# Moving the odd-numbered reloads of a matmul loop from the GpSimd queue to the SyncE and ScalarE queues

### What does this kernel compute?

```python
def bitlinear(x, W, b):
    w_scale = jnp.clip(jnp.mean(jnp.abs(W)), EPS, None)
    Wq = _ste(W, jnp.clip(jnp.round(W / w_scale), -1.0, 1.0) * w_scale)
    x_scale = jnp.clip(jnp.max(jnp.abs(x), axis=-1, keepdims=True), EPS, None)
    xq = _ste(x, jnp.clip(jnp.round(x * (QB / x_scale)), -QB - 1.0, QB) * (x_scale / QB))
    return jnp.einsum('bnd,hd->bnh', xq, Wq) + b
h = bitlinear(x, W1, b1)              # (2048, 1024) -> (2048, 4096) on each core
h = jax.nn.gelu(h, approximate=False)
return bitlinear(h, W2, b2)           # (2048, 4096) -> (2048, 1024)
# and then x = x + gb * that
```

### What was edited?

The odd slabs' loads leave the GpSimd queue. Their activations go to ScalarE's queue and their weights to SyncE's; the even slabs stay where they were. Two of the four load semaphores are exchanged for others that the kernel had already, and the two that are no longer used are not allocated. Output stores stay on GpSimd.

```diff
-                "sMW", "sW1a", "sW1b", "sGRa", "sGRb", "sW2", ...
+                "sMW", "sW1a", "sW1b", "sW2", ...
...
             for kc in range(HC):
                 pp = kc % 4
-                srd = ["sRDa", "sGRa", "sW1a", "sGRb"][pp]
+                srd = ["sRDa", "sRDb", "sW1a", "sW1b"][pp]
...
-                heng = "sync" if kc % 2 == 0 else "gpsimd"
-                weng = "scalar" if kc % 2 == 0 else "gpsimd"
+                heng = "sync" if kc % 2 == 0 else "scalar"
+                weng = "scalar" if kc % 2 == 0 else "sync"
                 p.on(heng, lambda E, kc=kc, pp=pp: E.dma_start(
                     out=H1Q2[pp], in_=h1qsp[kc]), wait=wv, inc=(srd, 16),
                     dma=True)
                 p.on(weng, lambda E, kc=kc, pp=pp: E.dma_start(
                     out=W2R[pp], in_=w2qsp[kc]), wait=wv, inc=(srd, 16),
                     dma=True)
```

More of the change, by code:

```diff
@@ L241, in build_nc @@
     semnames = ["sBR", "sMD", "sM1", "sM2", "sM3", "sLXa", "sLXb", "sCN", "sWMa", "sWMb", "sLWa", "sLWb",
-                "sMW", "sW1a", "sW1b", "sGRa", "sGRb", "sW2", "sW2b", "sW2c", "sW2d", "sLWc", "sLWd", "sSP", "sSPa", "sSPb", "sRDa", "sRDb",
+                "sMW", "sW1a", "sW1b", "sW2", "sW2b", "sW2c", "sW2d", "sLWc", "sLWd", "sSP", "sSPa", "sSPb", "sRDa", "sRDb",
                 "sFINa", "sFINb", "sMM", "sDV", "sAC", "sPL",
```

### Where does the old version spend its time?

One profiled execution on the slowest core, in us unless ns is written; L12 is line 12 of the kernel. 1 busy time (PEld: TensorE's weight loads), 2 busy tenths in 40 slices (PEclk: granted clock), 3 DMA queues, 4 the chain that ended last, 5 costly groups with the idle time before them and its releaser, 6 DMA issues.

```text
span 2651.0 us, 14721 instructions; the slowest of 8 cores (2634.2 to 2651.0 us)
## 1 busy us (share of the span) xinstructions
PE 944.0 (36%) x3370; PEld 345.0 (13%) x3428; DVE 1412.6 (53%) x1180; ACT 528.9 (20%) x452; POOL 241.7 (9%) x276
## 2 busy tenths in 40 slices
PE   0783333565533010068777010010110111274554
PEld 0110001222210000023333000000000000121221
DVE  1000042434543568876666657999999999301101
ACT  0203322332334121122323002212212121000000
POOL 0000000100000000022222110000000000111111
PEclk9895566777766555579999555565655555597877
DMA  6865301010000000023221841121211211486674
GB/s 200 279 211 194 134 0 48 24 48 24 25 23 32 0 0 0 0 80 111 100 108 72 273 115 63 64 79 40 79 57 62 79 40 56 130 298 210 235 247 164
DMA packets 68774, 265.45 MB, mean 100 GB/s; under 512 B 7632, under 2 KB 8016, under 8 KB 61264
## 3 DMA queue, kind: packets, MB, share of 16 engines
q1 hardware_dynamic: 29984, 130.04, 14.4%
q0 software_dynamic: 29056, 104.87, 11.5%
q10 hardware_dynamic: 9648, 29.60, 3.2%
HBM read 214.15 MB, written 50.33 MB: 100 GB/s over the span
## 4 chain that ended last, share of the span: by engine, by line
DVE 48%; DMA 17%; PE 13%; ACT 10%; issue 8%; DVEq 2%; POOL 1%; ACTq 1%; SPq 0%; POOLq 0%
DVE X L100 20%; DVE Hh L100 12%; DVE SC L100 7%; PE PB L734 6%; DMA M<-w2qsp 4%; DMA SC<-w2T 3%; PE PB L1335 3%; ACT X L100 2%; DVE M L100 2%; DMA RB<-w2qsp 2%; ACT SC L100 2%; DMA SC<-xT 2%; ACT Hh L100 2%; DMA out_img<-SC 2%; DMA WSTG<-w2T 2%
## 5 line engine op out<-in xcount | busy, mean ns | idle before, releaser
L100 DVE TENSOR_TENSOR SC<-PB,BS 128x512 f32<-128x512 f32 x160 | 110.7, 692 | 338.6 <-PE PB L1335 267.5
L734 PE MATMUL PB<-Hh,WSB 128*128 128x512 bf16 x752 | 192.0, 419 | 189.9 <-POOLq L56 131.3
L100 DVE TENSOR_TENSOR X<-X 128x2048 bf16<-128x2048 bf16 (+1 forms) x120 | 206.8, 1723 | 15.5 <-DVE X L100 2.5
L1052 PE MATMUL PB<-Hh,W1Q 128*128 128x512 bf16 x501 | 125.4, 411 | 225.5 <-POOLq L56 194.1
L1292 PE MATMUL PB<-Hh,M 128*128 128x512 bf16 x125 | 45.0, 535 | 307.8 <-DVEq L56 307.4
L100 DVE TENSOR_SCALAR X<-X 128x2048 bf16<-128x2048 bf16 (+1 forms) x145 | 139.0, 959 | 24.2 <-DVE Hh L100 4.9
L1335 PE MATMUL PB<-X,M 128*128 128x512 bf16 x376 | 103.7, 425 | 130.4 <-DMA M<-w2qsp 129.9
L100 ACT ACTIVATE X<-X 128x4096 bf16<-128x4096 bf16 (+1 forms) x24 | 73.2, 3048 | 372.5 <-DVEq L56 371.4
L1292 PE MATMUL PB<-X,RB 128*128 128x512 bf16 x125 | 45.8, 541 | 281.4 <-DVEq L56 280.9
L100 ACT ACTIVATE X<-SC,CPF 128x512 bf16<-128x512 f32 x128 | 92.4, 722 | 217.0 <-DVEq L56 214.6
L1052 PE MATMUL PB<-Hh,RB 128*128 128x512 bf16 x502 | 123.3, 404 | 31.7 <-DVEq L56 31.1
(11 more groups left out here) (175 smaller groups left out, 1513.0 us busy)
## 6 DMA issues: line engine op xcount, KB each, us to landing
X<-h1qsp SPq DMA_DIRECT2D x48, 512.0 KB, 6.2
X<-h1qsp POOLq DMA_DIRECT2D x48, 512.0 KB, 5.3
SC<-w1T POOLq DMA_DIRECT2D x32, 512.0 KB, 6.0
WSTG<-w1T SPq DMA_DIRECT2D x32, 512.0 KB, 3.8
h1sp<-X POOLq DMA_DIRECT2D x32, 512.0 KB, 2.9
WSTG<-wmodT SPq DMA_DIRECT2D x6, 2048.0 KB, 9.6
SC<-wmodT SPq DMA_DIRECT2D x12, 1024.0 KB, 9.1
SC<-w2T SPq DMA_DIRECT2D x12, 1024.0 KB, 7.5
```

What stands on the lines that cost most here:

```text
L100: ins = f(*a, **k)
L734: E.matmul(PB[pp + gi][:, :], WSB[:, gi * 1024 + k * 128: gi * 1024 + (k + 1) * 128], ntile(Hh, k, j), start=(k == 0), stop=(k == KC - 1)),
L1052: E.matmul(PB[jp][:, :], w1q[hc % 4][:, k * 128:(k + 1) * 128], ntile(Hh, k, j), start=(k == 0), stop=(k == KC - 1)),
```

### How long did it take before?

| | |
|---|---|
| median of 2 runs | 2648.49 us (2646.86 to 2650.13) |
| the profiled execution: its own time | 2652.59 us |
| the profiled execution: its span | 2651.0 us, slowest of 8 cores (2634.2 to 2651.0) |
| busy over the span: PE, DVE, ACT, POOL | 36%, 53%, 20%, 9% |
| HBM traffic | 214.15 MB read, 50.33 MB written |
| groups 1 to 3 with their evacuations | about 2301 us to the end of the span |

### What was expected?

The prediction took transfers, not TensorE, to set the pace in the last three groups. From 2648 us it took 6 us for heads and 12 for the steady part, giving 2630; allowing for contention, 2633 us, range 2613 to 2652.

### What happened to the run time?

Run time went down by 0.73%.

The kernel after takes 2634.2 us (median of 17 runs, 2624.93 to 2648.28), the kernel before 2653.98 us in the same comparison (median of 16 runs, 2641.21 to 2667.78). The ratio is 0.9927, with a 95% interval from 0.9909 to 0.9945: faster by 0.7%, some 19 us. The forecast was 2633 us, range 2613 to 2652.

A forecast was written before the change was run, and what follows sets the result against it.

The forecast's parts named there:

- step on cheaper bytes: Steady part of the last three groups: bytes off GpSimd's queue cost less engine time; 4 us a group, 12 us.
- four buffers a round trip apart: Steady part: buffers with round trips of about 7 us also limit the rate; a reason to take half of 8 us.
- step on the head of each group: Start of the last three groups: second slab's loads no longer behind output stores; 2 us each, 6 us.
- rival of two queues keeping less in flight: Last three groups: rate falls from 288 to about 250 GB/s, some 13 us longer each, 2688 us; no separate chance.

### Why was the prediction right in its number and wrong in its reasons?

**The main cause of the outcome.** Each of the last three groups multiplies 32 slabs, 0 to 31; a slab's two halves are its activations and its weights. In the kernel before, GpSimd's queue carries both halves of every odd slab, one behind the other, and both have landed only 8.52 us after the slab's buffer came free. With the wait for the first matmul (it starts at 8.87) and some 1.7 us of the slab's own matmuls, a turn of the four buffers takes 10.5 us, and the 3.15 MB of four slabs need only 9.6 us at 329 GB/s. The DMA engines therefore run dry in places: 92.1% busy at 299 GB/s in slabs 4 to 27. The change makes them 99.3% busy at 329 GB/s, and slabs 4 to 31 of the three groups take 200.2 us and not 219.9, which is the whole gain. With eight buffers and GpSimd's queue as before, the engines were 99.5% busy at 331 GB/s, so it isn't that this queue moves bytes too slowly. Nor is it the amount of traffic on it: with GpSimd still carrying half of the bytes, but never both halves of one slab, the stretch took 203.1 us. With only the odd weights moved to ScalarE's queue it took 204.6.

**The number was near by luck.** The prediction added 6 us for the starts of the three groups and 12 us for the rest of them to 18 us. Measured are a loss of 1.4 us, within noise, and a gain of 19.7. A term that wasn't there made up for one that was too small. The forecast of 2633 us also started from 2648 us, and the kernel before took 2654 beside the measured 2634.

**The step on cheaper bytes failed.** The prediction said that bytes leave a queue that costs 3.96% of the engines a MB for queues that cost 3.27%, halved the gain for queueing, and counted 12 us. Measured over all cores in slabs 4 to 27, the engines' time for a KB fell from 50.4 to 49.5 ns (92.1% of 16 engines at 299 GB/s, 99.3% at 329), 2%, or about 4 of the 19.7 us. The rest is idle engine time filled. The per-queue shares of one core had misled: with GpSimd's queue out of the loops the hardware queues' own cost was 3.68% a MB in a window as long, 83 us, so a queue's cost isn't its own alone. With eight buffers the software queue moved a MB in 3.01 us of the 16 engines' time, the hardware queues in 3.00. The remark in the prediction that four buffers a round trip apart "also limit the rate" was the real mechanism; I used it to shrink the term and should have made it the term.

**GpSimd's later start is not the whole cause.** The Trainium skill, "DMA: Bandwidth & Descriptors", section "Latency and other measured facts", gives about 0.6 us to the first byte from SyncE or ScalarE and about 1 us from GpSimd. The trace shows another delay, from the last matmul's end to the issue, and in it too GpSimd is the later: 0.07 us on SyncE, 0.54 and then 1.07 us on GpSimd. But with the odd activations alone held back by 0.83 us in the changed kernel, slabs 4 to 31 took 200.8 us and not 200.2. With both halves of the odd slabs in line on ScalarE's queue and about as late as on GpSimd (1.20 and 1.61 us after the release, against 1.10 and 1.69) they took 203.1.

**The step on the head of each group failed.** The prediction counted 6 us because the second slab's loads would no longer stand behind the output stores. The wait ahead of it did go, from 2.8 to 0.2 us a group, and the first four slabs of the three groups together took 8.4 us less. The prediction didn't ask what the earlier transfers would collide with. The loads of two more weight slabs are now issued ahead of the evacuation, which empties the 8 PSUM banks between two groups, and they move while its first output tiles are stored. The evacuation has only two output tiles, so a store must land before its tile can be used again. The first store of the evacuation ahead of group 1, in the chain of waits before and then after (start us, us, what):

```profile
2271.99 0.82 ACT SC L100
2274.44 3.83 DMA out_img<-SC
```

```profile
2277.81 0.82 ACT SC L100
2280.27 5.33 DMA out_img<-SC
```

Over all cores the first store of an evacuation went from 3.1 to 5.2 us, and the three evacuations from 75.4 to 83.2 us. The entry, from ScalarE's last evacuation step to the first weight load on TensorE, rose by 2.0; four loads now go out together on ScalarE's queue there. Evacuations, entry and first four slabs together took 124.1 us and not 122.7, a difference within the noise (standard error about 2.3 us). With the odd weights issued by ScalarE, and so after the evacuation, the first store was back at 3.1 us and the same sum was 118.9 us.

**The clock was a help that the prediction left out.** Before, 14.6 waits over 2 us stood between the slabs of a core, and in 5.1 slabs past the first four most of the matmuls ran at the lower of TensorE's two levels (1.2 GHz of 1.2 and 2.4), counted as slabs of over 2.6 us. Timeline of the kernel before, the second slab of a group, after an idle time of 3.24 us:

```profile
2308.84 3.57 PE L1335 MATMUL PB<-X,M 128*128 128x512 bf16 x8 [3.24 <-DMA M<-w2qsp]
```

Its eight matmuls take 3.57 us, those of a slab at full clock 1.89. After the change, 1.1 such waits and 0.1 such slabs are left. In slabs 4 to 31 the waits fell from 73.9 to 69.1 us and the slabs' own time from 146.3 to 132.3. That isn't a gain by itself where transfers set the pace: with eight buffers and full DMA engines 6.1 slabs a core were as slow. Where the round trip sets it, as in the kernel before, a slow slab also holds its buffer longer. A slab's own matmuls took 1.74 us on average before and 1.58 after, so they are some 0.2 of the 0.9 us by which a turn of the four buffers became shorter. No run separates the clock from the waits that go with it.

**The rival of two queues keeping less in flight** (250 GB/s, 2688 us) didn't come: two queues moved 329 GB/s. The Trainium skill, "DMA: Bandwidth & Descriptors", section "Queues, rings and completion order", says that each DMA engine takes the queues in turn, packet by packet; by that rule a queue with two thirds of the bytes should be late. The trace agrees weakly: with 66% of the bytes on ScalarE's queue the waits ahead of odd slabs grew from 36 to 44 us a core, but those ahead of even slabs fell from 33 to 26, and slabs 4 to 31 took only 3.2 us longer.

**What stays open.** Why GpSimd's queue in particular is slow with two halves in line isn't shown. Issued about as late, the two halves had landed 8.52 us after the release on GpSimd's queue and 8.12 on ScalarE's. In the kernel before, 4% of the time in slabs 4 to 27 has nothing outstanding but GpSimd's loads, or those and ScalarE's, and then only 2.7 to 4.3 of the 16 engines are busy on average, as if a few engines finished last. That is some 3 of the 8 points by which the engines fall short of full; about 4 more fall in the 94% of the time in which all three queues have loads outstanding and 15.3 engines are busy. The Trainium skill, same page, section "Latency and other measured facts", calls two of the 16 engines usually slower with GpSimd's descriptors; no run here shows which engines were late. Whether the 3 us between 200 and 203 us, with both halves on ScalarE's queue, come from unequal queues or are noise isn't settled either.

### What carries over to other kernels?

Where buffers are few, ask in the steady part whether the DMA engines are full. If they aren't, one buffer's round trip (release, issue, landing of its last part, its own compute) sets the pace, and not the bytes of all buffers over the full rate; here a DMA share of 92% hid 7 points that could be had in full. In this kernel it paid to have the parts of one buffer on different queues, at least no two of them in line on GpSimd's; which queue carried more bytes mattered little. What was fetched ahead of an evacuation that waits for its own stores was paid for in those stores.

### What did the runs show that I had not expected?

- With the odd activations issued 0.83 us later, their slab had landed only 0.09 us later (7.99 against 7.90 us after the release), while the engines were 99.6% busy: nearly all of the delay was absorbed.
- With two more loads of 256 KB in flight ahead of the first output store of an evacuation, it took 5.2 us and not 3.1.
- Eight buffers in place of four, with GpSimd's queue as before, raised the rate to 331 GB/s, but the time of GpSimd's activations from issue to landing rose from 5.6 to 11.9 us, and SyncE's only from 6.2 to 8.7.
